# The scan of a state-space layer: the product with the old state half a chunk earlier, the values' bank read first in VectorE's even halves, the state kept whole and copied blockwise by ScalarE

## The chip, the cores and the metric

One core of a Trainium2 chip runs one program. Its engines, TensorE (PE in the profile, PEld for its weight loads), VectorE (DVE), ScalarE (ACT), GpSimd (POOL) and the DMA queues, run side by side, each through its own instructions in order, and wait for one another by semaphores. The metric is the device time of one execution in microseconds; the kernel before takes 4272.86 us, the median of three runs (4269.07 to 4273.91).

## What is computed

A two-layer tower over 16 sequences of 512 tokens with 256 features: token embedding with rotary turn, attention, a ternary feed-forward block, a state-space layer, a routed feed-forward block. Everything of this case happens in the state-space layer (the program calls it `ssm`):

```
xz = hidden_states @ in_proj_w.T
x, z = jnp.split(xz, 2, axis=-1)                    # 512 channels each
x = silu(conv1d(x, conv_w, 4 taps) + conv_b)
dt = softplus(x @ dt_w.T + dt_b)                    # one per token and head, 8 heads
Bm, Cm = x @ B_w.T, x @ C_w.T                       # 8 heads x 64
def step(h, inp):                                   # h: 64 x 64 per head
    A_bar = exp(A * dt_t)
    h = A_bar * h + dt_t * B_t * x_t
    y_t = einsum('bhpn,bhn->bhp', h, C_t) + D * x_t
_, y = jax.lax.scan(step, h0, xs)
y = layernorm(y) * silu(z)
output = y @ out_proj_w.T
```

## The kernel before

`mamba_phase` runs the 16 sequences one after the other. The recurrence is not stepped token by token: a sequence is cut into four chunks of 128 tokens, and the eight heads into two halves of four, so that the **scan** of one sequence has eight halves, `i` = 0 to 7, with chunk `c = i // 2`, and a ninth turn of the loop that only finishes. What a token takes from its own chunk comes from products of the chunk's tokens; what it takes from earlier chunks comes from a **state** of 64 x 64 per head that is carried from chunk to chunk.

TensorE's steps, each a function in `@block.tensor`:

- `log_decays(i)` (L2362 to L2369) sums logarithms of decays into the bank `ps_decay`; ScalarE exponentiates it into `decay` (L2056).
- `b_dot_c(i)` (L2380): the scores of a half. VectorE multiplies them by the decays (`scores_of`, L2191).
- `y_within(i)` (L2392): what the chunk gives its own tokens, into the one bank `ps_y` that both halves of a chunk fill. The first half of the next chunk may overwrite it only after VectorE has read it (signal `y_read`).
- `new_state(c)` (L2409): what the chunk adds to the state, into `ps_state`, from GpSimd's `u_end` (L1927).
- `y_from_state(c)` (L2400): what the old state gives the tokens of chunk `c`, into a bank of the two-bank ring `ps`.
- `z_tile` (L83 to L85): a fourth of the next sequence's input product, which is fitted in between.

VectorE's work on a chunk stands in two functions, called in even turns of the loop. `update_state(c)` decays the old state (L2197) and adds the chunk's part (L2204; a plain copy, L2207, for chunk 0). `combine(c)` then scales the old state's product (L2214), adds `ps_y` to it (L2217; this is the read that frees the bank), adds the skip term (L2220) and takes the layer norm's statistics (L2226). The state lies in `state`, of 128 x 4 x 2 x 64: for each pair of heads a matrix with two 64 x 64 blocks on its diagonal and zeros elsewhere, so that one product of 128 x 128 serves two heads. Hence each step on the state is two instructions on 64 partitions.

In the odd turns 1 and 3 VectorE also runs the three taps of the next sequence's convolution for tiles 2 and 3 (`conv`, L2107; tiles 0 and 1 run ahead of the scan). ScalarE takes the products of `z_tile` out of the ring (L1956), and after its last exponential it applies silu to the convolved tiles (L1987, L1988; eight instructions behind a table load). The order on TensorE, VectorE and ScalarE is written out by hand in three loops over `i`; nothing is rearranged by a scheduler. After the scan TensorE multiplies the last `z_tile`, then `dt_product` of the next sequence (L2290), which needs all of the silu results, then that sequence's B and C products. The last of the 16 sequences has no next one, so neither convolution nor `z_tile`.

## Time and profile before

| | us |
|---|---|
| median of three runs | 4272.86 |
| the profiled execution | 4269.69 |
| its span from first to last instruction | 4267.90 |
| one sequence's period in the state-space layer | 92.2 |
| of it, the scan up to `dt_product` | 42.3 |

The profile is a record of one execution: for each instruction its engine, its start and its length, and for idle time of an engine the instruction that ended it. TensorE is busy for 85% of the whole span, VectorE for 57%, ScalarE for 51%, GpSimd for 47%. A start in a timeline minus the start of the next row on the same engine gives the pitch, what an instruction costs when the next one follows at once; its own length is a little more, as instructions overlap. The granted clock is the share of full speed at which TensorE's array runs, 1.00 (2.4 GHz) or 0.50 (1.2 GHz).

### The profile page before, as it was taken

What the parts mean: (1) busy time and instruction counts of PE and PEld (TensorE: products, weight loads), DVE (VectorE), ACT (ScalarE), POOL (GpSimd) and SP (SyncE); (2) the same over time, 40 slices, a digit from 0 to 9 for tenths busy, and PEclk for the clock granted to TensorE, in tenths of its full rate; (3) what the DMA queues carried; (4) which work ended last, traced back from release to release, by engine and by line L of the source; (5) the groups of instructions that cost most, each with busy time, mean ns of one, the idle gap of its engine ahead of it and who ended that gap; (6) DMA issues with size and microseconds to landing.
All of it is one profiled execution on the core that took longest, in us unless ns stands there. A gap on an engine that the chain in (4) does not pass through costs nothing. (4 is left out here: it accounts for less than half of the span.)

```text
span 4267.9 us, 63846 instructions
## 1 busy us (share of the span) xinstructions
PE 3632.6 (85%) x23104; PEld 2840.7 (67%) x23167; DVE 2440.3 (57%) x5852; ACT 2162.5 (51%) x3750; POOL 2003.7 (47%) x1823
## 2 busy tenths in 40 slices
PE   6799999995777577758998889998989689999998
PEld 5355555553555466647777777777777578888887
DVE  2577777774666577753445544444554377345554
ACT  0355555564555466654444444544444244456654
POOL 4667677631232255523334433334433266626775
PEclk9799999997888799978999988999998899999999
DMA  4455555541212111120000000000000053434442
GB/s 77 100 118 121 119 121 121 118 98 49 74 60 69 50 45 45 35 68 1 11 21 11 11 11 11 11 16 16 11 11 6 35 188 128 57 103 141 148 157 84
DMA packets 191473, 285.26 MB, mean 67 GB/s; under 512 B 24929, under 2 KB 172456, under 8 KB 182456
## 3 DMA queue, kind: packets, MB, share of 16 engines
q1 hardware_dynamic: 173800, 211.84, 20.0%
q0 software_dynamic: 17360, 69.34, 5.3%
q8 instruction: 186, 3.05, 0.3%
q14 instruction: 127, 1.04, 0.1%
HBM read 189.32 MB, written 93.39 MB: 66 GB/s over the span
## 5 line engine op out<-in xcount | busy, mean ns | idle before, releaser
L717 DVE CUSTOM_DVE_ANT_0 att_masked<-att_ps_s,att_mask_wide 128x512 f32<-128x512 f32 (+3 forms) x1024 | 453.3, 484 | 135.0 <-PE att_ps_s L835 108.4
L595 ACT ACTIVATE att_weights<-att_ps_t 128x512 f32<-128x512 f32 x640 | 365.2, 597 | 203.8 <-PE att_ps_t L852 203.1
L2766 ACT ACTIVATE moe_hid<-moe_ps_hid,moe_b_col 128x512 f32<-128x512 f32 x264 | 181.5, 688 | 305.6 <-PE moe_ps_hid L85 292.9
L83 PE MATMUL moe_ps_out<-moe_w_hi,moe_hid_hi 128*128 128x256 f32 x1056 | 302.9, 287 | 30.4 <-DVE moe_hid_lo L2881 29.7
L2881 DVE TENSOR_TENSOR moe_hid_lo<-moe_hid,moe_hid_hi 128x512 fp32r<-128x512 f32 x264 | 205.6, 784 | 181.3 <-ACT moe_hid_hi L2769 180.8
L85 PE MATMUL moe_ps_out<-moe_w_hi,moe_hid_lo 128*128 128x256 f32 x1056 | 299.6, 284 | 0.0
L84 PE MATMUL moe_ps_out<-moe_w_lo,moe_hid_hi 128*128 128x256 f32 x1056 | 298.7, 283 | 0.0
L850 PE MATMUL att_ps_t<-att_q_rows,att_k_rows 98*128 98x512 bf16 (+3 forms) x1024 | 278.4, 311 | 1.2 <-ACT att_weights L595 1.2
L835 PE MATMUL att_ps_s<-att_k_rows,att_q_rows 96*128 96x512 bf16 (+3 forms) x1024 | 255.2, 311 | 16.8 <-DMA att_k_rows<-att_heads 13.9
L1407 POOL TENSOR_TENSOR ffn_sq_acc<-ffn_sq_acc,ffn_hid_sq 128x512 f32<-128x512 f32 x112 | 156.2, 1394 | 183.0 <-ACT ffn_hid_sq L1462 180.3
L2392 PE MATMUL ssm_ps_y<-ssm_u_dt,ssm_decay 128*128 128x64 f32 x1024 | 162.0, 309 | 92.3 <-DVE ssm_xn L2217 60.0
L83 PEld LDWEIGHTS moe_ps_out<-moe_w_hi,moe_hid_hi 128*128 128x128 f32 x1056 | 199.9, 189 | 57.4 <-DVE moe_hid_lo L2881 46.6
L1920 POOL TENSOR_TENSOR ssm_u_dt<-ssm_u_tok,ssm_dt 128x512 f32<-128x512 f32 x64 | 64.7, 1042 | 366.4 <-ACT ssm_u_tok L1956 366.4
L1913 POOL TENSOR_TENSOR ssm_a_tri_hi<-ssm_triangles,ssm_a_hi 128x512 fp32r<-128x512 f32 x128 | 139.8, 1092 | 196.6 <-DVE ssm_a_lo L2164 108.9
L2392 PEld LDWEIGHTS ssm_ps_y<-ssm_u_dt,ssm_decay 128*128 128x128 f32 x1024 | 144.3, 218 | 110.1 <-issue 86.3
L83 PE MATMUL moe_ps_hid<-moe_xT_hi,moe_w_hi 128*128 128x512 f32 x528 | 215.0, 407 | 1.4 <-DVE moe_xT_lo L2864 1.4
L2107 DVE SCALAR_TENSOR_TENSOR ssm_u<-ssm_u_pad,ssm_conv_w,ssm_u 128x512 f32<-128x512 f32 x192 | 185.9, 975 | 50.5 <-ACT ssm_u L1982 45.9
L84 PE MATMUL moe_ps_hid<-moe_xT_lo,moe_w_hi 128*128 128x512 f32 x528 | 208.9, 396 | 0.0
L85 PE MATMUL moe_ps_hid<-moe_xT_hi,moe_w_lo 128*128 128x512 f32 x528 | 208.8, 395 | 0.0
L2056 ACT ACTIVATE ssm_decay<-ssm_ps_decay 128x512 f32<-128x512 f32 x128 | 74.8, 599 | 263.4 <-PE ssm_ps_y L2392 263.2
L84 PEld LDWEIGHTS moe_ps_out<-moe_w_lo,moe_hid_hi 128*128 128x128 f32 x1056 | 199.5, 189 | 9.4
L85 PEld LDWEIGHTS moe_ps_out<-moe_w_hi,moe_hid_lo 128*128 128x128 f32 x1056 | 199.7, 189 | 0.0
(394 smaller groups left out, 11519.4 us busy)
## 6 DMA issues: line engine op xcount, KB each, us to landing
att_heads<-att_head_split SPq DMA_DIRECT2D x64, 384.0 KB, 2.5
att_k_rows<-att_heads SPq DMA_DIRECT2D x192, 128.0 KB
att_q_rows<-att_heads SPq DMA_DIRECT2D x32, 384.0 KB, 4.6
h<-att_h SPq DMA_DIRECT2D x16, 512.0 KB, 6.1
att_q_rows<-att_heads SPq DMA_DIRECT2D x32, 256.0 KB, 5.5
attended<-att_xb SPq DMA_DIRECT2D x16, 512.0 KB, 3.0
mlp_x<-attended SPq DMA_DIRECT2D x16, 512.0 KB, 6.0
mlp_res<-h SPq DMA_DIRECT2D x16, 512.0 KB, 5.2
```

What stands on the lines that cost most here:

```text
L83: pe.matmul(out, w_hi, x_hi, start=first, stop=False, skip_group_check=shared_bank)
L84: pe.matmul(out, w_hi, x_lo, start=False, stop=False, skip_group_check=shared_bank)
L85: return pe.matmul(out, w_lo, x_hi, start=False, stop=last, skip_group_check=shared_bank)
L595: act.activation(weights[:, n % PT_SLOTS, :], ps_t[:, n % BANKS_T, :], ACT.Exp).then_inc(exp_done, 1)
L717: done = dve.tensor_tensor_reduce(masked[:, n % 3, at:at + size], bank[:, at:at + size], mask_wide[:, SEQ - size:SEQ], 1.0, -3.0e38, ALU.a ...
L835: mm = pe.matmul(out, q_rows[0:KS, place, qt * P:(qt + 1) * P], k_rows[0:KS, place, 0:(qt + 1) * P], start=True, stop=True, skip_group_che ...
L850: pe.matmul(out, k_rows[0:KT, place, kt * P:(kt + 1) * P], q_rows[0:KT, place, kt * P:SEQ], start=True, stop=False, skip_group_check=True)
L1407: pool.tensor_tensor(sq_acc[:, slot, :], sq_acc[:, slot, :], hid_sq[:, (k - 1) % RING, :], ALU.add).then_inc(sq_added.sem, 1)
L2107: dve.scalar_tensor_tensor(out=u[:, m, :], in0=u_pad[:, m, tap:tap + SEQ], scalar=conv_w[:, m, tap:tap + 1], in1=u[:, m, :], op0=ALU.mult, ...
L2392: mm = pe.matmul(ps_y[:, d], decay[:, i % 2, n, :], u_dt[:, c, d], start=True, stop=True)
L2766: act.activation(hid[:, h % RING, :], ps_hid[:, h % RING, :], ACT.Relu, bias=b1_col[:, n % 3, k:k + 1])
L2881: dve.tensor_tensor(hid_lo[:, h % RING, :], hid[:, h % RING, :], hid_hi[:, h % RING, :], ALU.subtract).then_inc(hid_split, 1)
```

## The change

- VectorE's state becomes `state`, whole, 128 x 4 x 64, without the zeros; each step on it is one instruction on 128 partitions. ScalarE's new `pair_state(c)` copies it in two instructions into `state_pairs`, which has the form with the zero blocks that the product needs.
- `y_from_state(c)` moves on TensorE from the even turn 2c + 2 to the odd turn 2c + 1, and waits for the signal `state_paired` of ScalarE.
- VectorE's two functions become five. In an even turn it reads the values' bank first (`read_y`) and then updates the state; in an odd turn it finishes the chunk before (`finish_y`), decays the state for the next update (`decay_old_state`), and scales the old state's product (`decay_y_old`).
- The third convolution tap of tile 3 moves from turn 3 to turn 5. `z_tile` moves from the turns 1, 3, 5 to 1, 4, 6, and ScalarE's taking of it from 2, 4, 6 to 2, 5, 7. The ring's order follows.

```diff
-        state = sb("state", [P, H // 2, 2, HD])
+        state = sb("state", [P, H // 2, HD])
+        state_pairs = sb("state_pairs", [P, H // 2, 2, HD])
...
-        scan_uses = z_uses[0:2] + old_uses[0:1] + z_uses[2:3] + old_uses[1:3] + z_uses[3:4]
+        scan_uses = (z_uses[0:1] + old_uses[0:1] + z_uses[1:2] + old_uses[1:2] + z_uses[2:3] + old_uses[2:3]
+                     + z_uses[3:4])
...
+            def pair_state(s, c):
+                wait(act, state_done, s, c + 1)
+                if c:
+                    wait_filled(act, ring, *at(s, f"y_old{c - 1}"))
+                for r in range(2):
+                    part = slice(r * HD, (r + 1) * HD)
+                    act.activation(state_pairs[part, :, r, :], state[part, :, :], ACT.Copy).then_inc(state_paired.sem, 1)
...
-                    if i in (2, 4, 6) and not last:
-                        m = i // 2 - 1
+                    if i > 1 and i % 2:
+                        pair_state(s, i // 2 - 1)
+                    if i in (2, 5, 7) and not last:
+                        m = (2, 5, 7).index(i)
                         take(at(s, f"z{m}"), z[:, 1 - slot, m, :], ACT.Copy)
...
+                def decay_old_state(c):
+                    wait(dve, state_done, s, c)
+                    dve.tensor_tensor(state_old[:, :, :], state[:, :, :], per_head(decay_state[:, c, :]),
+                                      ALU.mult).then_inc(state_decayed.sem, 1)
+
                 def update_state(c):
...
+                    if c:
+                        wait(dve, state_decayed, s, c)
+                        wait(dve, state_paired, s, 2 * c)
+                        dve.tensor_tensor(state[:, :, :], ps_state, state_old[:, :, :], ALU.add).then_inc(state_done.sem, 1)
+                    else:
+                        dve.tensor_copy(state[:, :, :], ps_state).then_inc(state_done.sem, 1)
+
+                def decay_y_old(c):
+                    place = at(s, f"y_old{c - 1}")
+                    wait_filled(dve, ring, *place)
+                    dve.tensor_tensor(heads(y_old), heads(ps[:, ring.bank(*place), :]),
+                                      per_head(decays[:, 0, c, :]), ALU.mult).then_inc(ring.free["dve"], 1)
+
+                def read_y(c):
                     wait(dve, y_summed, s, 2 * c + 2)
...
                 for i in range(HALVES + 1):
+                    c = i // 2
                     if i < HALVES:
                         scores_of(i)
-                    if i in (1, 3) and not last:
-                        conv(s, 2 + i // 2)
-                    if i and i % 2 == 0:
-                        c = i // 2 - 1
-                        if c < TT - 1:
-                            update_state(c)
-                        combine(c)
+                    if i % 2:
+                        if c:
+                            finish_y(c - 1)
+                            if c < TT - 1:
+                                decay_old_state(c)
+                        if not last:
+                            if i == 1:
+                                conv(s, 2)
+                            if i == 3:
+                                conv(s, 3, (0, 1))
+                            if i == 5:
+                                conv(s, 3, (2,))
+                        if c:
+                            decay_y_old(c)
+                    elif i:
+                        read_y(c - 1)
+                        if c < TT:
+                            update_state(c - 1)
+                finish_y(TT - 1)
...
-                    if i in (1, 3, 5) and not last:
-                        z_tile(s, i // 2)
-                    if i and i % 2 == 0:
-                        c = i // 2 - 1
-                        if c:
-                            y_from_state(c)
-                        if c < TT - 1:
-                            new_state(c)
+                    c = i // 2
+                    if i % 2 and c:
+                        y_from_state(c)
+                    if i % 2 == 0 and 0 < c < TT:
+                        new_state(c - 1)
+                    if i in (1, 4, 6) and not last:
+                        z_tile(s, (1, 4, 6).index(i))
```

`finish_y(c)` is the rest of the old `combine`: the skip term's addition and the statistics.

TensorE, turns 4 and 5 of a scan before: the scores and the products within the chunk, the sums of logarithms, then the old state's product and the new state's, then the scores of turn 5.

```order
L2380 MATMUL ssm_ps_scores<-ssm_cT,ssm_bT 128x128 x4
L2392 MATMUL ssm_ps_y<-ssm_u_dt,ssm_decay 128x64 x4
L2367 MATMUL ssm_ps_decay<-ssm_a_tri_hi,ssm_behind 128x512
L2368 MATMUL ssm_ps_decay<-ssm_a_tri_lo,ssm_behind 128x512
L2369 MATMUL ssm_ps_decay<-ssm_masked,ssm_ident 128x512
L2400 MATMUL ssm_ps<-ssm_state,ssm_cT 128x128 x4
L2409 MATMUL ssm_ps_small<-ssm_u_end,ssm_b_tok 64x64 x8
L2380 MATMUL ssm_ps_scores<-ssm_cT,ssm_bT 128x128 x4
```

The same place after, turns 3 and 4:

```order
L2408 MATMUL ssm_ps_scores<-ssm_cT,ssm_bT 128x128 x4
L2420 MATMUL ssm_ps_y<-ssm_u_dt,ssm_decay 128x64 x4
L2395 MATMUL ssm_ps_decay<-ssm_a_tri_hi,ssm_behind 128x512
L2396 MATMUL ssm_ps_decay<-ssm_a_tri_lo,ssm_behind 128x512
L2397 MATMUL ssm_ps_decay<-ssm_masked,ssm_ident 128x512
L2428 MATMUL ssm_ps<-ssm_state_pairs,ssm_cT 128x128 x4
L2408 MATMUL ssm_ps_scores<-ssm_cT,ssm_bT 128x128 x4
L2420 MATMUL ssm_ps_y<-ssm_u_dt,ssm_decay 128x64 x4
L2395 MATMUL ssm_ps_decay<-ssm_a_tri_hi,ssm_behind 128x512
L2396 MATMUL ssm_ps_decay<-ssm_a_tri_lo,ssm_behind 128x512
L2397 MATMUL ssm_ps_decay<-ssm_masked,ssm_ident 128x512
L2437 MATMUL ssm_ps_small<-ssm_u_end,ssm_b_tok 64x64 x8
```

The old state's product now stands a turn earlier, ahead of the scores of turn 4, and the new state's product is alone in the even turn.

VectorE before, turn 4 and the scores of turns 5 and 6 (`ssm_xn` is the memory of `y_old` and `y_sum`):

```order
L2191 TENSOR_TENSOR ssm_decay<-ssm_decay,ssm_ps_scores 128x2x2x128
L2197 TENSOR_TENSOR ssm_state_old<-ssm_state,ssm_decay_state 64x256 x2
L2204 TENSOR_TENSOR ssm_state<-ssm_ps_small,ssm_state_old 64x4x64 x2
L2214 TENSOR_TENSOR ssm_xn<-ssm_ps,ssm_decays 128x512
L2217 TENSOR_TENSOR ssm_xn<-ssm_ps_y,ssm_xn 128x512
L2220 TENSOR_TENSOR ssm_u_tok<-ssm_xn,ssm_u_tok 128x512
L2226 BN_STATS ssm_y_stats<-ssm_u_tok 128x6
L2191 TENSOR_TENSOR ssm_decay<-ssm_decay,ssm_ps_scores 128x2x2x128 x2
```

VectorE after, turns 3 and 4 and the scores of turn 5:

```order
L2204 TENSOR_TENSOR ssm_decay<-ssm_decay,ssm_ps_scores 128x2x2x128
L2241 BN_STATS ssm_y_stats<-ssm_u_tok 128x6
L2208 TENSOR_TENSOR ssm_state_old<-ssm_state,ssm_decay_state 128x256
L2120 SCALAR_TENSOR_TENSOR ssm_u<-ssm_u_pad,ssm_conv_w,ssm_u 128x512 x2
L2223 TENSOR_TENSOR ssm_xn<-ssm_ps,ssm_decays 128x512
L2204 TENSOR_TENSOR ssm_decay<-ssm_decay,ssm_ps_scores 128x2x2x128
L2230 TENSOR_TENSOR ssm_xn<-ssm_ps_y,ssm_xn 128x512
L2216 TENSOR_TENSOR ssm_state<-ssm_ps_small,ssm_state_old 128x256
L2204 TENSOR_TENSOR ssm_decay<-ssm_decay,ssm_ps_scores 128x2x2x128
```

Between the scores of turn 4 and the read of the bank, five instructions stood before; now the read follows at once, and the rest has gone to the odd turns.

ScalarE after, from the first exponentials of a scan to the table load of silu:

```order
L2067 ACTIVATE ssm_decay<-ssm_ps_decay 128x512 x3
L1959 ACTIVATE ssm_z<-ssm_ps 128x512
L2067 ACTIVATE ssm_decay<-ssm_ps_decay 128x512
L2018 ACTIVATE ssm_state_pairs<-ssm_state 64x4x64 x2
L2067 ACTIVATE ssm_decay<-ssm_ps_decay 128x512 x2
L2018 ACTIVATE ssm_state_pairs<-ssm_state 64x4x64 x2
L1959 ACTIVATE ssm_z<-ssm_ps 128x512
L2067 ACTIVATE ssm_decay<-ssm_ps_decay 128x512 x2
L2018 ACTIVATE ssm_state_pairs<-ssm_state 64x4x64 x2
L1959 ACTIVATE ssm_z<-ssm_ps 128x512
L1990 ACT_TABLE_LOAD
```

The three pairs of copies are new, and the last taking of a `z` product stands behind the last exponential and the last pair, right ahead of the table load.

## Rows read from the trace of the kernel before

**Rows 1.** Stretches: length, then busy us (count) of PE, PEld, DVE, ACT, POOL, clock.

```profile
2613.90:2656.20 42.30, 34.57 (x242) 27.38 (x244) 27.10 (x42) 13.16 (x22) 13.70 (x13) 0.84 0.01 1
2656.20:2706.10 49.90, 48.24 (x264) 39.36 (x263) 17.91 (x41) 30.87 (x52) 20.16 (x23) 0.97 0.07 22
3343.60:3380.40 36.80, 24.84 (x217) 20.03 (x218) 20.49 (x36) 4.20 (x8) 18.21 (x19) 0.90 0.01 1
```

**Rows 2.** L2392, the products within a chunk: what ended TensorE's idle time before them.

```profile
  DVE ssm_xn L2217: 60.0, 32
  DVE ssm_decay L2191: 30.1, 32
  DVE ssm_u_tok L2224: 18.4, 16
```

**Rows 3.** Timeline of TensorE, scan of sequence 7: start, length, instruction, count, idle before.

```profile
2613.92 0.72 PE L2380 MATMUL ssm_ps_scores<-ssm_cT,ssm_bT 64*128 64x128 f32 x8
...
2625.40 0.69 PE L2409 MATMUL ssm_ps_small<-ssm_u_end,ssm_b_tok 128*64 128x64 f32 x16
2626.01 0.71 PE L2380 MATMUL ssm_ps_scores<-ssm_cT,ssm_bT 64*128 64x128 f32 x8
...
2628.77 0.47 PE L2367 MATMUL ssm_ps_decay<-ssm_a_tri_hi,ssm_behind 128*128 128x512 f32 x1
...
2631.05 0.71 PE L2380 MATMUL ssm_ps_scores<-ssm_cT,ssm_bT 64*128 64x128 f32 x8
2631.69 1.10 PE L2392 MATMUL ssm_ps_y<-ssm_u_dt,ssm_decay 128*128 128x64 f32 x8
2632.60 0.48 PE L2367 MATMUL ssm_ps_decay<-ssm_a_tri_hi,ssm_behind 128*128 128x512 f32 x1
...
2633.39 1.05 PE L2400 MATMUL ssm_ps<-ssm_state,ssm_cT 128*128 128x128 f32 x8
2634.37 0.69 PE L2409 MATMUL ssm_ps_small<-ssm_u_end,ssm_b_tok 128*64 128x64 f32 x16
...
2648.10 1.07 PE L2392 MATMUL ssm_ps_y<-ssm_u_dt,ssm_decay 128*128 128x64 f32 x8 [1.87 <-DVE ssm_xn L2217]
2650.05 1.97 PE L2392 MATMUL ssm_ps_y<-ssm_u_dt,ssm_decay 128*128 128x64 f32 x8 [0.88 <-DVE ssm_decay L2191]
...
2656.17 3.74 PE L2290 MATMUL ssm_ps_small<-ssm_dt_w,ssm_u 128*128 128x8 f32 x32
2659.77 0.77 PE L83 MATMUL ssm_ps<-ssm_u_hi,ssm_bw_hi 128*128 128x512 f32 x1
```

**Rows 4.** Stretches of the same sequence at half clock; columns as in rows 1.

```profile
2639.07:2642.48 3.41, 3.41 (x10) 2.29 (x11) 0.40 (x1) 0.55 (x2) 0.00 (x0) 0.50 0.00 0
...
2649.31:2656.13 6.82, 6.08 (x22) 5.57 (x23) 2.77 (x6) 0.98 (x2) 0.00 (x0) 0.50 0.01 2
...
2659.55:2662.96 3.41, 3.41 (x11) 2.73 (x11) 2.05 (x10) 2.73 (x4) 0.66 (x2) 0.50 0.00 0
```

**Rows 5.** Timeline of VectorE, same scan: the first state, a convolution, a scaling.

```profile
2626.13 0.88 DVE L2207 COPY ssm_state<-ssm_ps_small 64x256 f32<-64x256 f32 x2 [1.72 <-PE ssm_ps_small L2409]
...
2628.97 3.78 DVE L2107 SCALAR_TENSOR_TENSOR ssm_u<-ssm_u_pad,ssm_conv_w,ssm_u 128x512 f32<-128x512 f32 x3
...
2646.53 0.69 DVE L2214 TENSOR_TENSOR ssm_xn<-ssm_ps,ssm_decays 128x512 f32<-128x512 f32 x1
```

**Rows 6.** Copies of 256 elements on ScalarE elsewhere: group, count, busy us, mean ns.

```profile
L1060 ACT ACTIVATE mlp_v_hi<-mlp_v_raw 128x256 fp32r<-128x256 f32 x1 | 0.4, 399 | 0.0
```

**Rows 7.** Timeline of GpSimd, same scan.

```profile
2626.27 1.04 POOL L1927 TENSOR_TENSOR ssm_u_end<-ssm_u_dt,ssm_decay_end 128x512 f32<-128x512 f32 x1 [2.92 <-PE ssm_ps_small L2409]
...
2629.26 1.49 POOL L1913 TENSOR_TENSOR ssm_a_tri_lo<-ssm_triangles,ssm_a_lo 128x512 fp32r<-128x512 f32 x1
```

**Rows 8.** Timeline of ScalarE, same scan: from silu's table load to its last instruction.

```profile
2644.73 1.28 ACT L1987 ACT_TABLE_LOAD   x1
...
2649.68 0.61 ACT L1988 ACTIVATE ssm_u<-ssm_u 128x512 f32<-128x512 f32 x1
```

48 lines of the change are left out of this document (16 added, 32 removed).

## The prediction

> **What bounds the kernel now.** I first read the stretches of one sequence of the state-space layer, that of sequence 7. Its period splits into the scan, 42.3 us in which TensorE is busy for 34.6, and 49.9 us in which it is busy for 48.2 [rows 1]. So outside the scan TensorE is the bound and the change touches nothing there. Inside it no engine is full (VectorE 27.1, ScalarE 13.2, GpSimd 13.7 of 42.3): the scan is bound by waits, and by a clock of 0.84.
>
> Second, who TensorE waits for. Before the products within a chunk (L2392) it sat idle for 60.0 us, 32 times, until VectorE had read the values' bank (L2217), that is 1.87 us in two places of each of 16 sequences, ahead of turns 5 and 7; for 18.4 us, 16 times (1.15 us), until the same read of chunk 0 (L2224); and ahead of the last half 0.88 us for the scores [rows 2, 3]. The reason is VectorE's order: scores, decay of the state, a wait for the new state's product, two additions, the old state's scaling, and only then the read, while TensorE has nothing else it may do.
>
> Third, the clock. Within the scan it is at half speed from 2639.07 for 3.41 us, from 2649.31 for 6.82 us, and again from 2659.55 for 3.41 us behind it [rows 4]; the first two follow the two waits of 1.87 us, the third follows `dt_product`, whose 32 tiny products are weight loads above all.
>
> Now the timeline in one measure: t is the time since the scan's first score product at 2613.92 [rows 3]. Turn 3 begins at t 12.09 (2626.01), `dt_product` at t 42.25 (2656.17), so 30.16 us lie between. At full clock the pitches are 0.64 us for the scores, 0.91 for the products within the chunk, 0.79 for the sums of logarithms, 0.98 for the old state's product, 0.61 for the new state's, and 2.28 for sums and a `z_tile` together, so 1.49 for the tile [rows 3]. From turn 3 on there are five, six, three, three, two and three of them: 3.20 + 5.46 + 2.37 + 2.94 + 1.22 + 4.47 = 19.66 us of work. The waits are 1.15 + 1.87 + 1.87 + 0.88 = 5.77. The remaining 4.73 us is what the half clock costs there.
>
> **The change part by part.**
>
> *The read comes first.* In turn 4 the read of the bank (`read_y`) now stands right behind the scores and needs only the products of turn 3 and the scaled old product, which `decay_y_old` has made a turn earlier. So the waits of 1.15 and twice 1.87 us go. The 0.88 us goes as well: the last scores no longer stand behind a whole `combine`. What is late next is TensorE's own work, if each new dependency is met in time.
>
> *The old state's product is early enough only if ScalarE's copy is.* It now waits for the new state's product (TensorE), the update (VectorE) and the pair of copies (ScalarE). For chunk 1 the new state's product ends at t 12.17; one copy of 0.42 us on VectorE (0.88 for two now [rows 5]) gives 12.63. A copy of 64 x 256 from SBUF on ScalarE is not in this trace; 128 x 256 elsewhere takes 0.40 [rows 6], the nearest row, so I take 0.40 each and a pair at 0.75 with the signals: done at t 13.4. TensorE reaches the product at 12.09 + 0.64 + 0.91 + 0.79 = 14.4: 1.0 us to spare. For chunks 2 and 3 the same sum gives 2.4 and 1.8 us. The bounds of a copy are 0.20, if half the partitions were half of the time, and 0.80, if the spread-out target doubled it; at the upper end a pair takes 1.6 and the first comes in time to 0.2 us, so this price moves nothing. On ScalarE the pair delays the next exponential by nothing, since that one waits for products of the turn behind it anyway.
>
> *VectorE's new order.* Two additions and two decays become one each, 3 x 0.45 saved beside TensorE. In turn 3 it does scores (t 12.8), statistics, decay, two taps, the scaling; three taps beside GpSimd took 3.78 [rows 5], so two take 2.5, and it reaches the scores of turn 4 at about t 17.4 and is done with them at 18.0. TensorE wants these at t 19.9, behind a `z_tile` that now stands in turn 4: 1.9 us to spare. The third tap in turn 5 costs 0.8 to 1.3 beside the next tile's slack.
>
> *GpSimd.* It begins `u_end` 0.18 us after the new state's product [rows 7], so at t 12.35, then the skip term and the two triangles of turn 6: four instructions at 1.04 us, 1.49 for those beside a tap [rows 7], done between t 16.4 and 17.4. TensorE wants the triangles at 12.09 + 3.32 + 1.55 = 17.0. I charge 0.4 us.
>
> *Where it stalls next: silu.* ScalarE may begin silu only after it has taken the third `z` product, which now stands in turn 6 and is taken behind the last exponential. From turn 3 TensorE needs 14.73 of the 19.66 us up to that product, so with the 0.4 it ends at t 27.2. Then 0.1 for the signal, 0.5 for the taking, and from table load to the end of silu 2649.68 + 0.61 - 2644.73 = 5.56 us [rows 8], and 0.1: `dt_product` can begin at t 33.5. TensorE is through with its own work at t 32.2, so it waits 1.3 us. Before, silu ended 6 us ahead of `dt_product` and was hidden.
>
> *The sum for the scan.* `dt_product` begins at 33.5 where it began at 42.25: 8.75 us less.
>
> *The clock.* I take full clock between turn 3 and `dt_product`, because the two stretches lost there followed the waits that go. Against that, the new wait of 1.3 us lies directly ahead of the 3.6 us of `dt_product`, a long run in which the array does little. A further half-clock stretch there would cost up to 3.41 us at about 0.46 lost (4.73 of the 3.41 + 6.82 us above [rows 4]), 1.6 us; the gain side is a stretch that is no longer there, also up to 1.6. I charge 0.9.
>
> The rule in the Trainium skill that bears on this stands on its page TensorE: Matmul & The Clock Gate, section A second HAM failure mode: psum-queue depth-cycling: short idle times between groups of matmuls, often enough, make the clock swing between half and full speed. Here the half-clock stretches behind the 1.87 us waits agree with it; by the rule the 4.73 us go with the waits, against it they stay, which is the first rival below.
>
> *The last sequence* has no tiles and no taps; its stretch of 36.8 us holds 24.8 us of TensorE's work [rows 1]. It loses one wait of 1.15 and two of 1.87, and from behind the last half the old state's product (0.98) and its scaling (0.7 [rows 5]), which stood there in series: 6.6, and 1 to 2 us for half clock at its end, where the mean is 0.90 [rows 1]. I take 8.
>
> **The sum.** 15 sequences x (8.75 - 0.9) + 8 = 117.8 + 8 = 125.8 us. The profiled execution took 4269.7, 3.2 less than the median of 4272.9; 4269.7 - 125.8 = 4143.9, and with the 3.2 added back 4147 for a median. With 7.0 us for a sequence (all of the 1.6 us of clock lost, and a little) to 8.75 (none): 4161 down to 4134.
>
> **The rivals.**
>
> 1. *The clock does not come back.* The half-clock stretches follow the small products and not the waits: of the 8.75 us, 4.73 are not won. 15 x 4.02 + 6 = 66, so 4207. For it: `dt_product` lowers the clock without any wait. Against: the products of turns 3 to 5 before the first wait of 1.87 run at full clock. Chance 0.15.
>
> 2. *VectorE becomes the bound of a chunk.* If GpSimd stretches the taps and decays further than reckoned and each chunk's chain is late by 1.2 us beyond its slack, 3.6 us of a sequence come back: 15 x 5.1 + 7 = 84, so 4189. Against: 1.9 us of slack. Chance 0.10.
>
> 3. *The clock comes back everywhere*, also where `dt_product` lowers it now: 8.75 + 1.6 = 10.35 us a sequence, 15 x 10.35 + 9 = 164, so 4109. Chance 0.08.
>
> 4. *Slower: TensorE stands behind ScalarE.* The old state's product now stands ahead of the scores of the next turn in TensorE's order, and its copies pass through four engines (GpSimd's `u_end`, TensorE, VectorE, ScalarE), each in order, with exponentials of the next halves queued behind the copy. If that chain is late by x beyond its slack in each of the three chunks, 3x is added to each sequence; from x = 2.9 us on the 8.75 is used up. At x = 3.3, the time of a whole turn, it is 15 x (9.9 - 8.75) = 17 more, so 4290. Against: the slack is 1.0, 2.4 and 1.8 us, so the chain would have to take 4 to 6 us longer than the rows give; GpSimd idles for 2.92 us ahead of `u_end` [rows 7]. Chance 0.05.
>
> 5. *It does not do what it says*: the scan shortens, but the time returns behind it, because something of the next sequence is not ready. VectorE's low parts of the silu results would be the first: they follow the last read, addition and statistics at 0.7 us each [rows 5] behind products that end at t 30.9, so they begin at t 33.4, and the B products begin only at 33.5 + 3.6 = 37.1. So within 0.2% of 4273. Chance 0.04.
>
> **How the numbers follow.** The forecast has 0.58, the rivals 0.15, 0.10, 0.08, 0.05 and 0.04. The predicted time is the forecast's, 4147. The range of 8 in 10 takes in rivals 2 and 3 and about half of the first: 4108 to 4205; the forecast's own is 4134 to 4161. Faster by over 0.2% (about what a measurement of this kernel can tell from no change, 8.5 us): 0.58 + 0.15 + 0.10 + 0.08 = 0.91; within: 0.04; slower: 0.05.
>
> **What would show it.** In the changed profile, TensorE's idle time for the read of the values' bank should fall from 60.0 + 18.4 us to under 10; the old state's product should not wait for ScalarE; a new wait of 1 to 2 us for silu's last result should stand ahead of `dt_product`; the period should be 84 to 85 us; the stretches at half clock from t 25 and t 35 should be gone. The prediction is wrong if ScalarE's copy or VectorE's scaling is what TensorE waits for, if the clock in the scan stays near 0.84, or if the stretch from `dt_product` to the next scan grows beyond 51 us.

## The result, and the profile after

The changed kernel takes 4160.57 us, the median of four runs (4156.06 to 4166.33), where the kernel before took 4273.25 (now with a fourth run); the ratio is 0.9742 with a 95% interval of 0.973 to 0.9755. The forecast was 4147 within 4134 to 4161 (4108 to 4205 with the rivals), so 113 us were won where 126 were forecast. The profiled execution took 4156.06 us, with a span of 4154.3 (before: 4267.9).

Where the 113.6 us between the two spans lie: the first scan starts 7.7 us earlier (1961.3 for 1969.0), in phases that the change doesn't touch; the 15 periods of the state-space layer take 1272.5 us where they took 1374.6, so 102.1 less; the last scan, up to the end of its statistics, takes 31.2 where it took 36.9, so 5.7 less; and all that follows takes 1.9 more.

The stretches of sequence 7 after, as in rows 1 (length, then busy us and count of PE, PEld, DVE, ACT, POOL, then clock, DMA share, GB/s): the scan up to `dt_product`, from there to the next scan, and the scan of the last sequence.

```profile
2558.65:2592.35 33.70, 30.27 (x240) 23.73 (x242) 25.32 (x42) 15.70 (x29) 13.39 (x13) 0.95 0.00 1
2592.35:2643.98 51.63, 49.93 (x261) 41.15 (x262) 16.82 (x36) 30.76 (x52) 20.13 (x23) 0.93 0.06 21
3233.75:3264.95 31.20, 24.22 (x217) 19.71 (x218) 20.92 (x31) 6.69 (x14) 18.24 (x19) 0.95 0.01 1
```

The scan is 8.6 us shorter, and its clock rose from 0.84 to 0.95. The stretch behind it, with the same work, grew by 1.7 us, and there the clock fell from 0.97 to 0.93. That is a fifth of the gain, given back.

What TensorE waited for ahead of the products within a chunk (now L2420), as in rows 2:

```profile
its engine sat idle before it (us, times) until:
  issue: 0.2, 1
```

The 60.0 and 18.4 us for the read of the bank are gone, and the 30.1 us for the scores too.

TensorE's timeline of sequence 7, as in rows 3 (start, length, engine, line, operation, what is written and read, count, in brackets the idle time before and what ended it); t counts from the first row:

```profile
2558.65 0.71 PE L2408 MATMUL ssm_ps_scores<-ssm_cT,ssm_bT 64*128 64x128 f32 x8
2560.66 0.47 PE L2395 MATMUL ssm_ps_decay<-ssm_a_tri_hi,ssm_behind 128*128 128x512 f32 x1 [1.29 <-ACT ssm_decay L2067]
...
2573.08 1.05 PE L2428 MATMUL ssm_ps<-ssm_state_pairs,ssm_cT 128*128 128x128 f32 x8
...
2574.71 1.10 PE L2420 MATMUL ssm_ps_y<-ssm_u_dt,ssm_decay 128*128 128x64 f32 x8
2575.72 0.50 PE L2395 MATMUL ssm_ps_decay<-ssm_a_tri_hi,ssm_behind 128*128 128x512 f32 x1
...
2592.38 5.59 PE L2318 MATMUL ssm_ps_small<-ssm_dt_w,ssm_u 128*128 128x8 f32 x32 [1.35 <-ACT ssm_u L1991]
2597.82 0.77 PE L83 MATMUL ssm_ps<-ssm_u_hi,ssm_bw_hi 128*128 128x512 f32 x1
```

`dt_product` (L2318) begins at t 33.73 in place of 42.25, behind a new wait of 1.35 us for silu, and then it takes 5.59 us where it took 3.74 [rows 3]. The reason stands in the stretches at half clock, as in rows 4:

```profile
2563.23:2566.64 3.41, 3.41 (x12) 2.67 (x12) 2.66 (x4) 0.60 (x1) 1.00 (x2) 0.50 0.02 5
2593.95:2600.78 6.83, 6.83 (x27) 6.25 (x27) 2.60 (x11) 3.44 (x6) 1.21 (x2) 0.50 0.01 2
```

The stretches from t 25 and t 35 [rows 4] are gone; one of 6.83 us now begins inside `dt_product`. The stretch near t 4.6 was there before as well, in every sequence; the prediction does not name it. Below it is called the early stretch.

What silu waited for on ScalarE, timeline of the same scan:

```profile
2571.32 0.86 ACT L2018 ACTIVATE ssm_state_pairs<-ssm_state 64x256 f32<-64x256 f32 x2 [1.18 <-DVE ssm_state L2218]
...
2583.99 0.60 ACT L2067 ACTIVATE ssm_decay<-ssm_ps_decay 128x512 f32<-128x512 f32 x1 [2.73 <-PE ssm_ps_y L2420]
2585.02 0.86 ACT L2018 ACTIVATE ssm_state_pairs<-ssm_state 64x256 f32<-64x256 f32 x2 [0.43 <-DVE ssm_state L2216]
2586.14 0.60 ACT L1959 ACTIVATE ssm_z<-ssm_ps 128x512 f32<-128x512 f32 x1 [0.27 <-PE ssm_ps L85]
2586.76 1.28 ACT L1990 ACT_TABLE_LOAD   x1
...
2591.71 0.61 ACT L1991 ACTIVATE ssm_u<-ssm_u 128x512 f32<-128x512 f32 x1
```

The last exponential ends at 2584.59, but silu's table load starts 2.17 us later, because two things stand between: the third pair of copies and the taking of the third `z` product. The experiments turn on these two.

### The profile page after: what moved, and what is told of

Its sections match the earlier page's. It is cut to its first block and busy times, and to the rows that moved or that the text cites. A ratio compares the mean times of both kernels' runs of the same rounds, so it can differ in the third digit from the quotient of the medians.

```text
span 4154.3 us, 63909 instructions
## 1 busy us (share of the span) xinstructions
PE 3591.4 (86%) x23104; PEld 2809.2 (68%) x23167; DVE 2390.1 (58%) x5772; ACT 2202.4 (53%) x3846; POOL 2005.3 (48%) x1823
## 3 DMA queue, kind: packets, MB, share of 16 engines
q14 instruction: 128, 1.05, 0.1%
## 5 line engine op out<-in xcount | busy, mean ns | idle before, releaser
L852 PE MATMUL att_ps_t<-att_ident,att_mask 128*128 128x128 bf16 x1024 | 196.6, 224 | 0.0
L850 PEld LDWEIGHTS att_ps_t<-att_q_rows,att_k_rows 98*128 98x128 bf16 x1024 | 102.0, 100 | 128.5 <-issue 54.4
L2796 ACT ACTIVATE moe_hid_hi<-moe_ps_hid,moe_b_col 128x512 fp32r<-128x512 f32 x264 | 180.9, 685 | 0.0
```

The lines of the kernel that those rows point to most:

```text
L850: pe.matmul(out, k_rows[0:KT, place, kt * P:(kt + 1) * P], q_rows[0:KT, place, kt * P:SEQ], start=True, stop=False, skip_group_check=True)
L852: mm = pe.matmul(out[:, 0:P], mask16[:, :], ident16[:, :], start=False, stop=True, skip_group_check=True)
L2796: act.activation(hid_hi[:, h % RING, :], ps_hid[:, h % RING, :], ACT.Relu, bias=b1_col[:, n % 3, k:k + 1]).then_inc(hid_act, 1)
```

## The experiments

Two theories were on the table. By the first, each part of the change is needed, as the prediction's chain has it: the read first, the old product early, the tiles late as cover, the copies as its price. By the second, VectorE's order carries the gain, and what the other parts bring is spent on the wait for silu. A third question was whether that wait, or `dt_product` itself, brings the half clock.

One table first, taken from the traces: per sequence, as means over sequences 1 to 14, the wait ahead of `dt_product`, the half clock inside it, its start in t, and the time from its start to the next scan ("behind"). "Early" counts those of the 14 sequences that have the early stretch, and "t, early" is the median start of `dt_product` in these alone. The ratios are to the kernel before on the same chip; the names are those of the experiments below.

| kernel | median us | ratio (95%) | wait | half clock in `dt_product` | t | behind | early | t, early |
|---|---|---|---|---|---|---|---|---|
| before | 4273.25 | 1 | none | 0.35 | 42.22 | 49.38 | 14 | 42.23 |
| after | 4160.57 | 0.9742 (0.973 to 0.9755) | 1.35 | 3.77 | 33.83 | 50.95 | 14 | 33.72 |
| old_place | 4163.74 | 0.976 (0.974 to 0.978) | 1.87 | 2.44 | 33.72 | 51.06 | 1 | 35.22 |
| read_last | 4155.22 | 0.9736 (0.972 to 0.9753) | 1.35 | 2.53 | 32.86 | 51.18 | 2 | 34.22 |
| tiles_back | 4168.84 | 0.9764 (0.9747 to 0.978) | 2.08 | 5.32 | 32.60 | 52.47 | 2 | 33.98 |
| state_blocks | 4149.69 | 0.9716 (0.97 to 0.9732) | 1.35 | 2.90 | 33.29 | 50.74 | 11 | 33.63 |
| tiles_alone | 4225.37 | 0.989 (0.9864 to 0.9915) | 0.15 | 1.25 | 38.53 | 50.14 | 3 | 39.75 |
| fill_wait | 4120.31 | 0.9655 (0.9638 to 0.9673) | 0.23 | 0.02 | 32.60 | 49.24 | 4 | 33.73 |
| z2_behind | 4127.76 | 0.9665 (0.9649 to 0.9682) | 0.69 | 2.70 | 31.74 | 51.07 | 4 | 32.87 |
| blocks_behind | 4099.29 | 0.9605 (0.9586 to 0.9623) | none | 0.66 | 31.02 | 49.37 | 1 | 32.49 |
| order_alone | 4121.45 | 0.9657 (0.964 to 0.9673) | none | 0.25 | 32.42 | 49.14 | 3 | 33.19 |
| blocks_tiles_back | 4137.99 | 0.9694 (0.9681 to 0.9707) | 0.82 | 3.02 | 31.54 | 51.32 | 2 | 32.88 |
| early_tile | 4088.54 | 0.9573 (0.9557 to 0.9589) | none | 0.67 | 29.49 | 50.17 | 0 | none |
| decay_by_column | 4157.87 | one run | 1.35 | 1.30 | 34.28 | 50.51 | 3 | 35.20 |

The early stretch must be kept apart. Both the kernel before and the changed one have it in all 14 sequences, so it drops out of their comparison; most variants have it in few, although, early_tile apart, their work and idle times ahead of it are the same. TensorE in fill_wait, sequences 8 and 9, whose scans begin at 2626.57 and 2708.72; the scores of turns 1 and 2:

```profile
2630.20 0.72 PE L2408 MATMUL ssm_ps_scores<-ssm_cT,ssm_bT 64*128 64x128 f32 x8 [0.69 <-DVE ssm_decay L2204]
...
2634.03 0.72 PE L2408 MATMUL ssm_ps_scores<-ssm_cT,ssm_bT 64*128 64x128 f32 x8
...
2712.35 0.71 PE L2408 MATMUL ssm_ps_scores<-ssm_cT,ssm_bT 64*128 64x128 f32 x8 [0.69 <-DVE ssm_decay L2204]
...
2717.77 0.71 PE L2408 MATMUL ssm_ps_scores<-ssm_cT,ssm_bT 64*128 64x128 f32 x8
```

Turn 2 begins at t 7.46 in the one, and at 9.05 in the other, which is at half clock from t 4.7 for 3.41 us: 1.59 us, or up to 24 us over 15 sequences. What decides whether a sequence has the early stretch was not tried. So the last column compares starts of `dt_product` with this stretch alike, and a difference of total times can hold some of it.

**old_place: the changed kernel with the old state's product back in the even turns.**

```diff
                     elif i:
+                        if c > 1:
+                            decay_y_old(c - 1)
                         read_y(c - 1)
...
-                        if c:
-                            decay_y_old(c)
...
-                    if i % 2 and c:
-                        y_from_state(c)
+                    if i % 2 == 0 and c > 1:
+                        y_from_state(c - 1)
```

> Of the changed kernel, the old state's product and its scaling go back to the even turns (the product ahead of the new state's product, the scaling ahead of the read of the bank). Theory: the earlier product buys little, since in the even turns TensorE has 0.61 us of new state, 1.49 of a tile and 0.64 of scores between that product and the next one that needs the bank, and VectorE needs only about 1.5 us for scaling and read: 4153 to 4169, no new wait for the read. Rival: the earlier product is what removed the waits of 1.87 us: two of them come back, with the half clock that followed them, 15 x (3.7 to 8.5), so 4216 to 4288.

The wait for the read did not come back: 0.8 us in all of the program. Between the old product and the products that need the bank TensorE now has the new state's product, a tile and the scores, 0.61 + 1.49 + 0.64 = 2.74 us by the pitches of rows 3, and behind these the scaling and the read are hidden. So the product's earlier place, which the change is named for, isn't needed for the read while the tiles stand where they stand. The time is that of the changed kernel within the intervals, but not because the place is worth nothing: with the early stretch alike `dt_product` begins 1.5 us later (t 35.22 for 33.72), with a new wait of 0.79 us in turn 4 for GpSimd's triangles; that the early stretch is gone from 13 sequences hides this.

**read_last: the changed kernel with the read behind the state's update.**

```diff
                     elif i:
-                        read_y(c - 1)
                         if c < TT:
                             update_state(c - 1)
+                        read_y(c - 1)
```

> Of the changed kernel, the read of the values' bank goes back behind the state's update in the even turns. Theory: the tile in turns 4 and 6 covers it; only turn 2, which has no tile behind the new state, shows a wait, 0.7 us: 15 x 0.7 = 10 more, 4171. Rival: the order on VectorE is the change's gain: TensorE waits 1 us or more in each of three turns and the clock falls as before, 45 to 115 more, 4206 to 4276.

A wait of 8.8 us in 16 places came back, 0.55 us in each sequence, in turn 2 alone; the total time did not rise. The wait for silu is the same 1.35 us. With the early stretch alike `dt_product` begins 0.5 us later (t 34.22 for 33.72), and that the early stretch is gone from 12 sequences hides this. So the read ahead of the update is worth about half a microsecond a sequence, and the waits of 1.87 us stay away without it: the rest of the old `combine` no longer stands ahead of the read.

**tiles_back: the changed kernel with the tiles in turns 1, 3, 5 and their takings in 2, 4, 6.**

```diff
-                    if i in (1, 4, 6) and not last:
-                        z_tile(s, (1, 4, 6).index(i))
+                    if i in (1, 3, 5) and not last:
+                        z_tile(s, i // 2)
```

> Of the changed kernel, the tiles of z go back to the turns 1, 3, 5 and their taking to 2, 4, 6. Theory: with the read first and the old product early no turn needs the tile as cover; but the last state and its copies come behind all three tiles, so that silu begins later against TensorE's own work and the wait ahead of dt_product is 2.0 us for 1.35: 15 x 0.65 = 10 more, 4170. Rival: the tile in the even turns is the cover for VectorE's chain; without it TensorE waits about 1 us in turns 4 and 6, and the clock falls: 30 to 100 more, 4190 to 4260.

The wait for silu did not shorten; it grew to 2.08 us. ScalarE's timeline, sequence 7, shows why:

```profile
2593.15 0.60 ACT L2067 ACTIVATE ssm_decay<-ssm_ps_decay 128x512 f32<-128x512 f32 x1 [1.14 <-PE ssm_ps_y L2420]
2594.17 0.85 ACT L2018 ACTIVATE ssm_state_pairs<-ssm_state 64x256 f32<-64x256 f32 x2 [0.43 <-DVE ssm_state L2216]
2595.04 1.28 ACT L1990 ACT_TABLE_LOAD   x1
```

The taking is gone from between, and the copies still hold the table load up: 1.29 us from the end of the exponential, where it was 2.17. The wait grew even so, because TensorE comes to `dt_product` 0.5 us earlier (33.98 - 2.08 for 33.72 - 1.35) and the last exponential, which now has all the tiles ahead of it, ends 1.1 us later with the early stretch alike.

**state_blocks: the changed kernel with VectorE keeping the block form, two instructions for each step, and no copies.**

```diff
-                    if i > 1 and i % 2:
-                        pair_state(s, i // 2 - 1)
...
+                        wait_filled(dve, ring, *at(s, f"y_old{c - 1}"))
+                    for r in range(2):
+                        part = slice(r * HD, (r + 1) * HD)
+                        if c:
+                            dve.tensor_tensor(state_pairs[part, :, r, :], ps_state[part], state_old[part, :, :],
+                                              ALU.add).then_inc(state_done.sem, 1)
```

> The changed kernel without ScalarE's copies: VectorE keeps the state as blocks and writes them itself, two instructions a step on 64 partitions; the order of everything else stays. Theory: the copies are hidden, since silu waits for the third tile of z and not for them, and VectorE's four extra instructions of 0.45 us lie in its slack of over 1 us a turn: 4153 to 4169. Rival: the whole state is what keeps VectorE in time: TensorE waits 0.4 to 0.9 us more in each chunk, 15 to 40 more, 4176 to 4200.

The mirror image: no copies, and the wait stays at 1.35 us, since the taking of the third `z` product holds the table load by itself, 2.17 us from the end of the exponential as in the changed kernel. ScalarE's timeline, sequence 7:

```profile
2578.40 0.60 ACT L2057 ACTIVATE ssm_decay<-ssm_ps_decay 128x512 f32<-128x512 f32 x1 [2.73 <-PE ssm_ps_y L2414]
2580.56 0.60 ACT L1957 ACTIVATE ssm_z<-ssm_ps 128x512 f32<-128x512 f32 x1 [1.55 <-PE ssm_ps L85]
2581.17 1.28 ACT L1988 ACT_TABLE_LOAD   x1
```

So the copies hide behind the taking: undone alone they give back nothing of the 2.17 us, while undoing the taking alone gives 0.88. The time is 11 us less, with intervals that just overlap, and about half of that is the early stretch, in 11 sequences for 14 (5 us).

**tiles_alone: the kernel before with nothing but the tiles and their takings moved.**

```diff
-                    if i in (2, 4, 6) and not last:
-                        m = i // 2 - 1
+                    if i in (2, 5, 7) and not last:
+                        m = (2, 5, 7).index(i)
...
-                    if i in (1, 3, 5) and not last:
-                        z_tile(s, i // 2)
...
+                    if i in (1, 4, 6) and not last:
+                        z_tile(s, (1, 4, 6).index(i))
```

> The kernel before with one part alone: the tiles of z in turns 1, 4, 6 behind the new state's product, their taking in 2, 5, 7, the ring's order to match; VectorE's order, the state and the place of the old product stay as before. Theory: 1.49 us of each wait of 1.87 us is covered, twice in 15 sequences, and with short waits the half clock behind them goes too: 15 x (3.0 to 7.7), less about 1 us a sequence for silu: 4172 to 4243. Rival: the tile only moves the wait, because VectorE's chain of 4 us behind the new state is the bound: within 0.2% of 4273.

4225.37 us, ratio 0.989 (0.9864 to 0.9915). The waits ahead of the products within a chunk:

```profile
  DVE ssm_xn L2218: 32.3, 26
  DVE ssm_decay L2192: 28.4, 32
  DVE ssm_u_tok L2225: 18.3, 16
```

The tile as cover takes half of the 60.0 us of rows 2 and nothing of the rest. So the tiles by themselves bring 1.1%, and the rest of the 2.6% is not theirs.

**fill_wait: the changed kernel with five products that nobody reads, ahead of `dt_product`.**

```diff
                     z_tile(s, IB - 1)
+                    wait(pe, state_done, s + 1, 0)
+                    for _ in range(5):
+                        pe.matmul(ps_small[:, 384:512], ident[:, :], triangles[:, 0, :], start=True, stop=True)
                     dt_product(s + 1)
```

> The changed kernel with five added 128 x 128 products between the last tile of z and dt_product, into columns of the small bank that nothing reads: TensorE works through most of the wait of 1.35 us for silu. It adds work that the result does not use. Theory: the wait ahead of dt_product is what puts dt_product at half clock (5.4 us where it took 3.6 before); with the wait filled it takes 3.6 to 3.8 again: 15 x 1.8 = 27 less, 4133. Rival: the small products of dt_product lower the clock by themselves: dt_product stays at 5.4 us and the time at 4161, within 8.

Added work made the kernel some 40 us faster, 0.9655 for 0.9742, which is more than the 27 expected. TensorE, sequence 7:

```profile
2575.07 1.28 PE L2465 MATMUL ssm_ps_small<-ssm_triangles,ssm_ident 128*128 128x128 f32 x10
2576.58 3.74 PE L2318 MATMUL ssm_ps_small<-ssm_dt_w,ssm_u 128*128 128x8 f32 x32 [0.23 <-ACT ssm_u L1991]
```

The 1.28 us lie where the wait was, with the early stretch alike `dt_product` starts no later (t 33.73 for 33.72), and it takes 3.74 us in 13 of the 14 sequences (3.81 in the other). From its start to the next scan a sequence is 1.71 us shorter, 26 us in 15, close to the 27 of the theory; the rest is the early stretch, in 4 sequences for 14 (17 us). So it is the idle time ahead of it, and not `dt_product` by itself, that puts it at half clock so often. The idle time does not decide alone: in read_last, with the same 1.35 us, `dt_product` takes 3.74 us in three of the 14 sequences and up to 6.46 in the others. Behind `dt_product` the clock still falls, as before the change (2.91 us of half clock in a sequence for 3.07).

**z2_behind: the changed kernel with the third tile behind the last half, and its taking behind silu.**

```diff
-                    if i in (1, 4, 6) and not last:
-                        z_tile(s, (1, 4, 6).index(i))
+                    if i in (1, 4) and not last:
+                        z_tile(s, (1, 4).index(i))
                 if not last:
-                    z_tile(s, IB - 1)
+                    for m in range(2, IB):
+                        z_tile(s, m)
```

> The changed kernel with the third tile of z moved behind the last half on TensorE, and taken by ScalarE behind silu; the ring's order to match. Theory: silu begins behind the last pair of copies, 0.8 us sooner, and the wait ahead of dt_product falls from 1.35 to about 0.6 us: 15 x 0.75 = 11 less, 4149, and up to 27 less again if dt_product is back at full clock, 4122. Rival: the later taking holds up the B products through the ring, or the wait moves elsewhere: 4161 or more.

The wait is 0.69 us and the time 33 us less, so the taking, undone alone, does show. About half of the 33 us is the early stretch, in 4 sequences for 14 (17 us); with it alike `dt_product` begins 0.85 us earlier. The copies still stand ahead of silu: 1.30 us from the end of the last exponential to the table load.

**blocks_behind: z2_behind and state_blocks together.**

```diff
-                    if i > 1 and i % 2:
-                        pair_state(s, i // 2 - 1)
-                    if i in (2, 5, 7) and not last:
-                        m = (2, 5, 7).index(i)
+                    if i in (2, 5) and not last:
+                        m = (2, 5).index(i)
                         take(at(s, f"z{m}"), z[:, 1 - slot, m, :], ACT.Copy)
...
                         silu(s, m)
-                    take(at(s, f"z{IB - 1}"), z[:, 1 - slot, IB - 1, :], ACT.Copy)
+                    for m in range(2, IB):
+                        take(at(s, f"z{m}"), z[:, 1 - slot, m, :], ACT.Copy)
```

> Both together: the third tile of z behind the last half and taken behind silu, and no copies on ScalarE, so that silu begins right behind the last exponential. Theory: silu's last result is there when TensorE is through, so the wait of 1.35 us goes: 15 x 1.35 = 20 less, 4141, and with dt_product at full clock 15 x 1.8 less again, 4114. Rival: something else is late in its place (VectorE's last scores, the ring, the B products): 4150 or more.

The table load follows the last exponential at once, no wait is left ahead of `dt_product`, it takes 3.93 us in the mean, and the time is 4099.29, 15 us under the theory's 4114; the early stretch, in one sequence for 14, is worth 22 us. This is the first run in which both causes are gone, and it is faster than either alone, by 28 and 50 us. In five of the 14 sequences `dt_product` is at half clock for 1.0 to 2.2 us though nothing waits ahead of it.

**order_alone: the kernel before with VectorE's new order, and nothing else.** The old product in the even turns, the tiles in 1, 3, 5, the block form, no copies.

```diff
+                    elif i:
+                        if c > 1:
+                            decay_y_old(c - 1)
+                        read_y(c - 1)
+                        if c < TT:
+                            update_state(c - 1)
```

(`finish_y`, `decay_old_state` and the taps stand in the odd turns as in the changed kernel.)

> The kernel before with VectorE's new order of work alone: the bank is read ahead of the state's update, the rest of the old combine and the state's decay stand in odd turns. The old state's product stays in the even turns, the z tiles in turns 1, 3 and 5, and VectorE keeps the block form of the state, without ScalarE's copies. Theory (the order carries most of the gain, and the other parts only cover for what is left): between the old state's product and the products of turn 5 TensorE then has 0.61 + 0.64 = 1.25 us of other work, while scaling and reading take 0.7 + 0.7 and two signals, so a wait of 0.3 to 0.9 us stays in two places of a sequence, and some half clock behind it; silu is hidden as before, since the third tile is early, or waits for some 2 us as in the kernel with the tiles put back. Time 4165 to 4200. Rival A (each part undone alone cost nothing because each is worth nothing): as the changed kernel, 4150 to 4168, with no wait for the read. Rival B (the earlier product is needed, once the tiles no longer cover for it): waits for the read of 1 us and over, and 4215 or more.

It is faster than the whole change: 0.9657 (0.964 to 0.9673) for 0.9742, 4121 for 4161 us. This is under every range given, the theory's 4165 to 4200 among them: it had the waits ahead of the products right, left silu's open, and had the clock wrong. Of the 40 us some 19 are the early stretch, in 3 sequences for 14; with it alike `dt_product` begins 0.53 us earlier than in the changed kernel, and the time behind its start is 1.81 us shorter. Sequence 7, ScalarE and then TensorE:

```profile
2571.57 0.60 ACT L2056 ACTIVATE ssm_decay<-ssm_ps_decay 128x512 f32<-128x512 f32 x1 [1.14 <-PE ssm_ps_y L2413]
2572.18 1.28 ACT L1987 ACT_TABLE_LOAD   x1
...
2577.13 0.61 ACT L1988 ACTIVATE ssm_u<-ssm_u 128x512 f32<-128x512 f32 x1
```

```profile
2566.55 1.08 PE L2413 MATMUL ssm_ps_y<-ssm_u_dt,ssm_decay 128*128 128x64 f32 x8 [0.41 <-DVE ssm_xn L2223]
...
2580.36 3.78 PE L2311 MATMUL ssm_ps_small<-ssm_dt_w,ssm_u 128*128 128x8 f32 x32
```

The table load follows the last exponential at once, silu is done 2.6 us ahead of `dt_product`, and that doesn't wait. What this order leaves is 0.41 us for the scaling in two places of a sequence, where 1.87 stood, and 0.33 for the last scores, where 0.88 stood.

**blocks_tiles_back: order_alone with the old product's earlier place.** Seen from the changed kernel: no copies, and the tiles in turns 1, 3, 5.

```diff
+                        if c:
+                            decay_y_old(c)
                     elif i:
-                        if c > 1:
-                            decay_y_old(c - 1)
...
-                    if i % 2 == 0 and c > 1:
-                        y_from_state(c - 1)
+                    if i % 2 and c:
+                        y_from_state(c)
```

> The changed kernel without two things that stand on ScalarE ahead of silu: the third pair of copies (VectorE keeps the block form) and the third z tile's taking behind the last exponential (tiles back in turns 1, 3, 5). The earlier place of the old state's product stays; so this differs from the kernel with VectorE's order alone (4121 us) by that place only. Theory (each of the two holds silu back by itself, 1.3 us and over, so that undoing one showed nothing, and both undone show the gain): silu's table load follows the last exponential at about t 25.5 and silu ends at t 31.1, while TensorE has finished its own work at t 30.3, so a wait of 0.7 us is left in place of 1.35 and 2.08; and as no wait for the read is left, the time is 4105 to 4130, about that of VectorE's order alone. Rival A (the earlier product itself is what costs the 40 us): 4145 and more. Rival B (the earlier product is worth the 0.8 us of waits for the scaling that VectorE's order alone leaves in each sequence, and a half-clock stretch with them): 4085 to 4100.

4137.99 us, 8 above the range of the theory and below that of rival A. The interval (0.9681 to 0.9707) lies above that of order_alone. The earlier product alone does what it is for, with no wait for the read or the scaling, and `dt_product` starts 0.9 us earlier in the mean (t 31.54 for 32.42; 0.3 us with the early stretch alike). But TensorE now comes to `dt_product` before silu is done:

```profile
2579.36 5.18 PE L2312 MATMUL ssm_ps_small<-ssm_dt_w,ssm_u 128*128 128x8 f32 x32 [0.81 <-ACT ssm_u L1989]
```

It waits 0.81 us, takes 5.18 in place of 3.74, and the stretch behind its start grows by 2.2 us (51.32 for 49.14). A gain of 0.9 us becomes a loss of 1.3.

**early_tile: blocks_behind with the first tile moved from turn 1 to turn 0,** into the first idle time of the scan.

```diff
+                    if i == 0 and not last:
+                        z_tile(s, 0)
                     if i + 2 < HALVES:
                         log_decays(i + 2)
...
-                    if i in (1, 4) and not last:
-                        z_tile(s, (1, 4).index(i))
+                    if i == 4 and not last:
+                        z_tile(s, 1)
```

> The best version so far (third z tile behind the last half, VectorE keeping the blocks, 4099 us) with its first z tile moved from turn 1 to turn 0, ahead of the sums of logarithms for which TensorE waits 1.29 us there. Theory: 1.49 us of work fill this idle time, so a sequence is 1.0 to 1.3 us shorter, and the half-clock stretches at t 4.6, which follow the two early idle times, are gone in all sequences: the time is 4075 to 4088. Rival: the exponentials of turn 2 come later by the same amount, because the sums of logarithms now start 0.2 us later and the next exponential is what turn 2 waits for, so the idle time only moves to turn 1 or 2: 4095 to 4105.

4088.54 us, ratio 0.9573: at the edge of the 4075 to 4088 expected, and the fastest kernel of this study. TensorE at the scan's start, sequence 7:

```profile
2529.62 0.71 PE L2402 MATMUL ssm_ps_scores<-ssm_cT,ssm_bT 64*128 64x128 f32 x8
2530.27 0.50 PE L83 MATMUL ssm_ps<-ssm_xT_hi,ssm_in_hi 128*128 128x512 f32 x1
...
2531.77 0.39 PE L2389 MATMUL ssm_ps_decay<-ssm_a_tri_hi,ssm_behind 128*128 128x512 f32 x1
...
2533.24 0.72 PE L2402 MATMUL ssm_ps_scores<-ssm_cT,ssm_bT 64*128 64x128 f32 x8 [0.62 <-DVE ssm_decay L2192]
```

The idle time of 1.29 us ahead of the sums of logarithms is filled, and `dt_product` starts 1.53 us earlier in the mean. Half clock in the first 9 us of a scan is gone from all sequences, but in blocks_behind it was left in one of 14 already, so this run doesn't tell whether the idle time is its cause. About half of the 1.53 us is lost behind the scan (50.17 us for 49.37), where a half-clock stretch now follows `dt_product` in all sequences and no longer in nine of 14. Why that is so wasn't tried.

**decay_by_column: the changed kernel with the state's decay as four instructions with one tensor and a value per partition.** It is about the last sequence; see the section on the hardware.

```diff
-                    dve.tensor_tensor(state_old[:, :, :], state[:, :, :], per_head(decay_state[:, c, :]),
-                                      ALU.mult).then_inc(state_decayed.sem, 1)
+                    for q in range(H // 2):
+                        dve.tensor_scalar(out=state_old[:, q, :], in0=state[:, q, :], scalar1=decay_state[:, c, q:q + 1],
+                                          scalar2=None, op0=ALU.mult).then_inc(state_decayed.sem, 1)
```

> The changed kernel with VectorE's decay of the state made of four instructions of 128x64 with one SBUF tensor and a value for each partition, in place of one of 128x256 with two SBUF tensors. Of interest is the last sequence, where that one instruction took 4.74 us against 0.41 us elsewhere, while GpSimd ran its own products back to back. Theory (an instruction of VectorE with two inputs from SBUF is held up by GpSimd's, one with a single tensor isn't): there the four take under 1.2 us together, and TensorE's wait of 1.51 us for the scores behind them is gone. Rival (whatever VectorE runs there is held up): the four together take over 3 us there. The time of the whole moves by under 5 us either way, 4152 to 4166.

The four took 5.79 us there, so the rival held. They were held up elsewhere too: in sequence 7 the four of turn 3 take 3.37 us where the one took 0.61, and TensorE waits 1.50 us for the scores behind them. The single time was 4157.87 us; that it isn't longer goes with the early stretch, which 3 sequences have for 14.

## Why the prediction came out as it did

*The read first:* right. The 78.4 us of waits for it fell to none, and the 30.1 us for the scores with them.

*The old product and the copies:* right. One copy takes 0.42 us (0.40 was taken), the first pair ends at t 13.53 (13.4), and the product begins at t 14.43 (14.4). TensorE never waits for ScalarE's copies, so rival 4 had no start.

*VectorE:* the two taps took 2.97 us (2.5), and the scores of turn 4 began at t 18.1 (17.4). TensorE wanted them at t 20.2, so 1.4 of the 1.9 us of slack were left. Rival 2 did not happen.

*GpSimd:* charged 0.4 us. It cost 0.10: the sums of turn 4 start that much behind their pitch (2575.72 - 2574.71 - 0.91), as the triangles they need are done at t 17.0.

*The wait for silu:* predicted at 1.3 us and `dt_product` at t 33.5; it was 1.35 and 33.73. The reason given was not all of it: the taking of the third `z` product was named, the third pair of copies was not, though both stand ahead of silu in ScalarE's order.

*The clock:* between turn 3 and `dt_product` right, half clock there falling from 10.23 us in a sequence to none; the early stretch, which lies ahead of turn 3, stayed. **The step that was mis-sized is the charge for the new wait: 0.9 us, and it cost 1.70** (8.52 us earlier at `dt_product`, 6.82 won in the period of sequence 7, 92.15 to 85.33). The 0.9 was a middle between 0 and 1.6, and the upper end was the right one. The prediction spoke of one stretch of up to 3.41 us; it is 6.83 long, and 4.0 of it falls on `dt_product`, which takes 5.59 us for 3.74. That the wait brings it is shown by fill_wait, whose edit fills the idle time and changes nothing else. The rule named in the prediction, on the page TensorE: Matmul & The Clock Gate of the Trainium skill, section A second HAM failure mode: psum-queue depth-cycling, was used there for the waits that went. For the one that came the runs agree with it in the mean: kernels with idle times of 0.69 to 2.08 us ahead of `dt_product` have 1.3 to 5.3 us of half clock in it, the one with 0.23 us has 0.02, and those with none 0.25 to 0.67; tiles_alone, which waits in some sequences only, has 1.25, and single sequences differ, as read_last shows.

Two of the prediction's own signs fell on the wrong side, both for this reason. The period was to be 84 to 85 us and is 85.33. And the stretch from `dt_product` to the next scan, which was not to grow beyond 51 us, takes 51.63 in sequence 7 and over 51 in 12 of the 14; the mean of 50.95 takes in sequence 14, which has the last sequence behind it and takes 44.1. The total stayed in its range because the range allowed for the whole 1.6 us. Its upper end is put 1 us too high: 7.0 us for a sequence give 4160, not 4161, and the measured 4160.57 lies there.

*The last sequence:* 8 was taken and 5.7 came. 1.51 us of the difference is a wait of TensorE for VectorE, whose decay of the state took 4.74 us in place of 0.41 (next section but one). Half clock of 3.41 us follows that wait, and from these scores to the next TensorE takes 4.96 us (3251.47 to 3256.43) where sequence 7 takes 3.33, so 1.6 more. Together this is 0.8 more than the 2.3 missing; what came better than taken by as much wasn't traced.

So of the 125.8 us, 15 x (7.85 - 6.81) = 15.6 and 2.3 were not won, which leaves 107.9. The two profiled executions differ by 5.8 us more than that, 7.7 ahead of the first scan less 1.9 behind the last, in phases where the code is the same; that part of the total is luck.

What the prediction did not ask: whether the parts of the change need one another. For the gain they don't. By ratio: VectorE's order alone 0.9657; with the product earlier 0.9694; with the later tiles too 0.9716; with the copies, which is the whole change, 0.9742. The gain of the change is that of its order, 3.4%, less 0.9% for the three other parts together. Of these 0.9%, some 40 us, about 19 are the early stretch, of which no part is shown to be the cause; the rest stands in the table, in the wait for silu and the half clock that goes with it. The prediction rightly took `dt_product`'s start from the end of silu, but credited the earlier arrival of TensorE there without asking which parts of the change it needs; an arrival ahead of silu wins nothing, and it costs clock.

## What to carry to other kernels

Where a change removes a wait, look up what the bound engine meets next and whether that can be earlier too: here everything that stood between the last exponential and silu on ScalarE was worth more than a further microsecond on TensorE. A short idle time directly ahead of a run of small products can cost more than its length (1.35 us of it cost 1.70 more behind it), and here even work for nobody was better put there. Of a change with several parts, undo pairs as well as single parts: where two parts hold the same successor back, one can hide behind the other, and its single test says "no effect". And before two times are compared, compare the clock in stretches that the edit doesn't touch: here a stretch of half clock that came and went by itself hid losses of 0.5 and 1.5 us a sequence.
